# Causal attention started at the end of a scan: queries and keys are projected transposed and prepared inside the scan and inside the attention loop

**Trace summary.** One profiled execution on the slowest core, in us unless ns is written; L12 is line 12 of the kernel. 1 busy time (PEld: TensorE's weight loads), 2 busy tenths in 40 slices (PEclk: granted clock), 3 DMA queues, 4 the chain that ended last, 5 costly groups with the idle time before them and its releaser, 6 DMA issues. The chain is left out here.

```text
span 1153.6 us, 16916 instructions
## 1 busy us (share of the span) xinstructions
PE 821.6 (71%) x5899; PEld 402.6 (35%) x5899; DVE 828.2 (72%) x2741; ACT 673.4 (58%) x1075; POOL 247.7 (21%) x147
## 2 busy tenths in 40 slices
PE   2754677776765258898999989998877565672575
PEld 1311232322323112222222224665664444551364
DVE  6789999999997444342223324454798999999896
ACT  6584545556455358899999994322666555540331
POOL 3036957566661000000000000000140010101000
PEclk7887998989798679999999999999888776775886
DMA  5000000000001554020000000000000000000000
GB/s 211 0 1 0 1 1 0 1 0 0 1 1 37 89 133 58 1 31 1 1 1 1 1 1 1 1 1 1 1 1 2 2 2 2 1 3 1 0 10 27
DMA packets 14119, 18.09 MB, mean 16 GB/s; under 512 B 1118, under 2 KB 12830, under 8 KB 13774
## 3 DMA queue, kind: packets, MB, share of 16 engines
q1 hardware_dynamic: 14030, 16.97, 6.5%
HBM read 12.47 MB, written 4.49 MB: 15 GB/s over the span
## 5 line engine op out<-in xcount | busy, mean ns | idle before, releaser
L1150 ACT ACTIVATE arena<-ps 128x1024 f32<-128x1024 f32 (+3 forms) x320 | 261.0, 921 | 23.7 <-PE ps L1199 19.8
L811 POOL TENSOR_TENSOR arena<-arena 128x1024 f32<-128x1024 f32 x64 | 152.0, 2375 | 83.5 <-DVE arena L454 61.3
L1199 PE MATMUL ps<-arena 128*32 128x512 f32 (+3 forms) x1280 | 151.6, 546 | 9.6 <-DVE arena L1003 5.4
L454 DVE TENSOR_TENSOR_SCAN arena<-ps,arena 128x512 f32<-128x512 f32 x128 | 154.9, 1252 | 0.5 <-ACT ps L567 0.4
L1178 PE MATMUL ps<-arena 51*128 51x512 bf16 (+3 forms) x640 | 101.3, 356 | 45.3 <-ACT arena L1150 21.0
L745 PE MATMUL ps<-arena,pack 128*128 128x512 f32 x256 | 131.3, 637 | 2.7 <-DVE arena L461 2.7
L1003 DVE TENSOR_TENSOR arena<-arena 128x256 f32<-128x256 f32 x128 | 52.5, 424 | 89.9 <-ACT arena L1150 88.1
L567 ACT ACTIVATE ps<-arena 128x512 f32<-128x512 f32 x128 | 86.8, 689 | 38.9 <-DVE arena L454 38.3
L732 PE MATMUL ps<-arena 96*128 96x512 bf16 x128 | 44.2, 430 | 88.7 <-DVE arena L461 77.3
L553 ACT ACTIVATE arena<-ps 128x512 f32<-128x512 f32 x64 | 38.2, 597 | 84.4 <-PE ps L732 84.4
L1178 PEld LDWEIGHTS ps<-arena 51*128 51x128 bf16 x640 | 26.0, 93 | 166.7 <-ACT arena L1150 141.8
(11 more groups left out here) (300 smaller groups left out, 1598.9 us busy)
## 6 DMA issues: line engine op xcount, KB each, us to landing
arena<-k_parts_dram SPq DMA_DIRECT2D x48, 64.0 KB
arena<-q_parts_dram SPq DMA_DIRECT2D x48, 64.0 KB
pack<-in_pack_dram SPq DMA_DIRECT2D x1, 1600.0 KB, 9.5
q_parts_dram<-arena SPq DMA_DIRECT2D x4, 384.0 KB, 4.8
k_parts_dram<-arena SPq DMA_DIRECT2D x4, 384.0 KB, 7.5
pack<-in_pack_dram SPq DMA_DIRECT2D x1, 1238.5 KB, 12.0
out_dram<-x SPq DMA_DIRECT2D x4, 256.0 KB, 2.3
pack<-in_pack_dram SPq DMA_DIRECT2D x1, 833.5 KB, 5.0
```

Of the source, the lines that this page charges most:

```text
L454: v.tensor_tensor_scan(states[:, it % 2, hf, :], bank(DECAY_BANK + hf), inflow[:, it % 2, hf * TC:(hf + 1) * TC], first, ALU.mult, ALU.add ...
L811: g.tensor_tensor(inflow[:, it % 2, :].rearrange("p (a t) -> p a t", a=2), du[:, :, c * TC:(c + 1) * TC], b_wide[:, it % 2, :].unsqueeze(1 ...
L1150: s.activation(probs[:, k % 4, :, q0:CH], b[:, :, q0:CH], ACT.Exp, scale=HD ** -0.5)\
L1199: i = pe.matmul(ps[32 * hh:32 * hh + VW, ACC_BANK * 512 + q0:(ACC_BANK + 1) * 512], vp[:, kt, at:at + VW], probs[:, (2 * n + hh // 2) % 4, ...
```

**Old kernel.**

| what | value |
|---|---|
| time, median of 3 | 1155.51 us (1150.42 to 1156.17) |
| profiled execution: time, span | 1155.39 us, 1153.6 us |
| busy share PE, DVE, ACT, POOL | 71%, 72%, 58%, 21% |
| mean granted TensorE clock | 0.863 |

**Reference program.**

```python
# the scan, and its output
def step(state, inp):
    dA, dBu, c = inp
    state = dA * state + dBu
    y = jnp.einsum('bdn,bn->bd', state, c)
    return (state, y)
...
y = jnp.transpose(ys, (1, 0, 2)) + u * D
y = y * _silu(res)
return y @ out_proj_w.T + x_copy
...
# attention, on the layer's next normalised input
h = _rms(x, n1_w)
heads = lambda w_: (h @ w_.T).reshape(B, T, HEADS, HD).transpose(0, 2, 1, 3)
q = _rms(heads(wq), qn_w)
k = _rms(heads(wk), kn_w)
v = heads(wv)
scores = jnp.einsum('bhqd,bhkd->bhqk', q, k) * HD ** (-0.5)
causal = jnp.tril(jnp.ones((T, T), bool))
scores = jnp.where(causal[None, None], scores, -jnp.inf)
attn = jax.nn.softmax(scores, axis=-1)
ao = jnp.einsum('bhqk,bhkd->bhqd', attn, v).transpose(0, 2, 1, 3).reshape(B, T, C) @ wo.T
```

**Modification.** Queries and keys are now projected with channels on the partitions (weights as the stationary operand), so the transposes fall away. The mean square of a head is a product with a block matrix of ones, and its root is taken as exp(-0.5 ln). A chunk takes five uses ("slots") of one PSUM bank: query, its squares' sums, key, its sums, values. Chunks 0 and 1 take them in the iterations of scan chunks 2 and 3; chunk 0 is also split there, by GpSimd and ScalarE. Chunk 1 is split by VectorE in the first attention units; chunks 2 and 3 take their slots, roots and splits inside units of query chunks 0 to 2. The finishing work of scan chunk 3 moves into the first units too. Each chunk has its own stacks of rows, some in space of weight packs whose loading (packs 3 and 4) moves behind. The kernel's seldom-used branch for large weights becomes a second copy of the attention loop; for TensorE the expert part stands in both copies. Of the old functions, the lines that go are left out below.

```diff
+            range_vector(v, chain)
+            chain(v.tensor_reduce(silu_b[:, 1, 0:HEADS], ident.rearrange("p (h d) -> p h d", d=HD), AX.X, ALU.add))
+            v.tensor_copy(head_ones.rearrange("p (h d) -> p h d", d=HD),
+                          silu_b[:, 1, 0:HEADS].unsqueeze(2).to_broadcast([P, HEADS, HD])).then_inc(sem("head_ones_made"), 1)
+            v.memset(eps_heads[:, :], 1.1920929e-07).then_inc(sem("head_ones_made"), 1)
...
-            last = NCH - 1
-            range_vector(v, chain)
-            finish_vector(v, chain, last, GATE_AT)
-            copy_values(v, 0)
-            finish_vector(v, chain, last, X_AT)
-            mean_squares(v, chain, 0)
-            finish_vector(v, chain, last, NORM_AT)
-            unit_heads(v, chain, 0)
-            copy_values(v, 1)
...
+                if c == NCH - 1:
+                    part_scalar(s, n)
+                if c >= 2:
+                    prepare_scalar(s, c - 2, n)
...
+                if c >= 2:
+                    prepare_tensor(pe, c - 2, n)
...
             if n == TURN_AT:
+                if c >= 1:
+                    pe.wait_ge(sem("slot_read"), SLOTS_OF * c)
                 turn_tensor(pe, "b", c, at=OUT_BANK)
...
+                if c == 1 and n < 2:
+                    clear_pool(g, n)
+                if c == NCH - 1:
+                    part_pool(g, n)
...
+        k_stack = [words(arena, at, [SLOTS, CH], BF16) for at in (0, 2048, 12294, 14342)]
+        q_stack = [words(space, at, [SLOTS, CH], BF16)
+                   for space, at in ((packs[4], 0), (arena, 23622), (arena, 25670), (arena, 16390))]
+        vp = [words(space, at, [4, VP])
+              for space, at in ((packs[1], 0), (arena, 30790), (arena, 20486), (arena, 21154))]
+        heads = [words(packs[3], 0, [2, CH]), words(packs[3], 1024, [2, CH]),
+                 words(arena, 18438, [2, CH]), words(arena, 19462, [2, CH])]
+        roots = [words(packs[3], 2048, [2, CH])] * 2 + [words(arena, 27718, [2, CH])] * 2
+        parts = words(packs[0], 2, [2, 3, CH], BF16)
...
+        def slot_ready(engine, c, slot):
+
+            engine.wait_ge(sem("slot_made"), SLOTS_OF * c + slot + 1)
+
+        def copy_values(engine, c):
+
+            slot_ready(engine, c, 4)
+            engine.wait_ge(sem("vp_cleared"), 2 * (c + 1))
+            dst = vp[c][:, :, 0:HEADS * (HD + 1)].rearrange("p t (h d) -> p t h d", d=HD + 1)[:, :, :, 0:HD]
+            return dst, bank(TURN_BANK).rearrange("p (t h d) -> p t h d", t=4, d=HD)
+
...
+        def roots_scalar(s, c, last):
+            r = roots[c][:, :, :].rearrange("p a b -> p (a b)")
+            s.wait_ge(sem("head_ones_made"), 2)
+            if last is None:
+                chain_ln = s.activation(r, r, ACT.Ln, scale=1.0 / HD, bias=eps_heads[:, :])
+                chain_ln.then_inc(sem("qk_logs"), 2)
+            else:
+                s.activation(roots[c][:, 0, :], roots[c][:, 0, :], ACT.Ln, scale=1.0 / HD, bias=eps_heads[:, :])\
+                    .then_inc(sem("qk_logs"), 1)
+                s.activation(roots[c][:, 1, :], last, ACT.Ln, scale=1.0 / HD, bias=eps_heads[:, :])\
+                    .then_inc(sem("slot_read"), 1)
+        def exps_scalar(s, c):
+            r = roots[c][:, :, :].rearrange("p a b -> p (a b)")
+            s.activation(r, r, ACT.Exp, scale=-0.5).then_inc(sem("qk_root"), 1)
+        def prepare_scalar(s, c, n):
+            b = bank(TURN_BANK)
             for side in range(2):
+                if n == 5 + 4 * side:
+                    slot_ready(s, c, 2 * side)
+                    if c > 0:
+                        s.wait_ge(sem("qk_unit"), 2)
+                    s.activation(roots[c][:, side, :], b, ACT.Square).then_inc(sem("qk_squared"), 1)
+                    s.activation(heads[c][:, side, :], b, ACT.Copy, scale=w(("qn", "kn")[side])).then_inc(sem("slot_read"), 1)
+            if n == 7:
+                slot_ready(s, c, 1)
+                s.activation(roots[c][:, 0, :], b, ACT.Copy).then_inc(sem("slot_read"), 1)
+            if n == 11:
+                slot_ready(s, c, 3)
+                s.wait_ge(sem("slot_read"), SLOTS_OF * c + 3)
+                roots_scalar(s, c, b)
+            if n == 13:
+                dst, src = copy_values(s, c)
+                s.activation(dst, src, ACT.Copy).then_inc(sem("slot_read"), 1)
+            if n == 14:
+                s.wait_ge(sem("slot_read"), SLOTS_OF * c + 4)
+                s.wait_ge(sem("qk_logs"), c + 1)
+                exps_scalar(s, c)
+        def part_scalar(s, n):
+            x0 = heads[0][:, :, :]
+            if n == 3:
+                s.wait_ge(sem("qk_unit"), 2)
+                s.activation(parts[:, :, 0, :], x0, ACT.Copy).then_inc(sem("qk_high"), 1)
+            if n == 8:
+                s.wait_ge(sem("qk_rest"), 2)
+                s.activation(parts[:, :, 1, :], x0, ACT.Copy).then_inc(sem("qk_high"), 1)
+        def part_pool(g, n):
+            for side in range(2):
+                o = heads[0][:, side, :]
+                if n == side:
+                    g.wait_ge(sem("qk_root"), 1)
+                    g.tensor_tensor(o, o, roots[0][:, side, :], ALU.mult).then_inc(sem("qk_unit"), 1)
+                if n == 5 + side:
+                    g.wait_ge(sem("qk_high"), 1)
+                    g.tensor_tensor(o, o, parts[:, side, 0, :], ALU.subtract).then_inc(sem("qk_rest"), 1)
+                if n == 9 + side:
+                    g.wait_ge(sem("qk_high"), 2)
+                    g.tensor_tensor(parts[:, side, 2, :], o, parts[:, side, 1, :], ALU.subtract)\
+                        .then_inc(sem("qk_parts_ready"), 1)
+        def split_vector(v, chain, c, step):
+            o, r = heads[c][:, :, :], roots[c][:, :, :]
+            if step == 0:
+                v.wait_ge(sem("qk_root"), c + 1)
+                if c < 2:
+                    chain(v.tensor_tensor(o, o, r, ALU.mult))
+                else:
+                    for side in range(2):
+                        v.scalar_tensor_tensor(o[:, side, :], o[:, side, :], w(("qn", "kn")[side]), r[:, side, :],
+                                               ALU.mult, ALU.mult).then_inc(sem("qk_unit"), 1)
+                    v.wait_ge(sem("qk_unit"), 2 * c)
+            if step == 1:
+                v.wait_ge(sem("parts_stored"), 32 * c)
+                chain(v.tensor_copy(parts[:, :, 0, :], o))
+            if step == 2:
+                chain(v.tensor_tensor(o, o, parts[:, :, 0, :], ALU.subtract))
+            if step == 3:
+                chain(v.tensor_copy(parts[:, :, 1, :], o))
+            if step == 4:
+                v.tensor_tensor(parts[:, :, 2, :], o, parts[:, :, 1, :], ALU.subtract).then_inc(sem("qk_parts_ready"), 2)
+        def slot_vector(v, chain, c, slot):
+            slot_ready(v, c, slot)
+            side = slot // 2
+            if slot == 4:
+                dst, src = copy_values(v, c)
+                v.tensor_copy(dst, src).then_inc(sem("slot_read"), 1)
+            elif slot % 2 == 0:
+                v.tensor_copy(heads[c][:, side, :], bank(TURN_BANK)).then_inc(sem("slot_read"), 1)
+                v.wait_ge(sem("slot_read"), SLOTS_OF * c + slot + 1)
+                v.tensor_tensor(roots[c][:, side, :], heads[c][:, side, :], heads[c][:, side, :], ALU.mult)\
+                    .then_inc(sem("qk_squared"), 1)
+            else:
+                v.tensor_copy(roots[c][:, side, :], bank(TURN_BANK)).then_inc(sem("slot_read"), 1)
+        def slot_tensor(pe, c, slot):
+            side = slot // 2
+            if c < 2 and slot == 0:
+                pe.wait_ge(sem("pack2_loaded"), 16)
+                pe.wait_ge(sem("stats"), NT + 4 * (c + 2))
+            if slot > 0:
+                pe.wait_ge(sem("slot_read"), SLOTS_OF * c + slot)
             cols_ready(pe, "b", c + 1)
+            if slot == 4:
                 for j in range(4):
+                    t = 4 * c + j
+                    i = pe.matmul(bank(TURN_BANK, C, j * C), hT[:, t * P:(t + 1) * P], w("wqkv", 2 * C, 3 * C),
+                                  start=True, stop=True)
+            elif slot % 2 == 0:
+                i = pe.matmul(bank(TURN_BANK), w("wqkv", side * C, side * C + C), hT[:, c * CH:(c + 1) * CH],
+                              start=True, stop=True)
+            else:
+                pe.wait_ge(sem("head_ones_made"), 2)
+                pe.wait_ge(sem("qk_squared"), 2 * c + side + 1)
+                i = pe.matmul(bank(TURN_BANK), head_ones, roots[c][:, side, :], start=True, stop=True)
+            i.then_inc(sem("slot_made"), 1)
+        def prepare_tensor(pe, c, n):
+            if n in (3, 5, 7, 9, 11):
+                slot_tensor(pe, c, (n - 3) // 2)
...
+        SLOT_UNITS = {(0, 1, 3): (2, 0), (0, 2, 3): (2, 1), (1, 0, 6): (2, 2), (1, 0, 7): (2, 3), (1, 1, 6): (2, 4),
+                      (2, 0, 6): (3, 0), (2, 0, 7): (3, 1), (2, 0, 8): (3, 2), (2, 0, 9): (3, 3), (2, 0, 10): (3, 4)}
+        TURN_UNIT = (0, 3, 3)
```

(169 more changed lines are left out.)

211 lines of the change are left out of this document (57 added, 154 removed).

**After the run.** Change in run time: -2.6%.

The kernel took 1125.11 us in the median (1123.2 to 1127.16), against 1155.84 us (1150.42 to 1157.83) before: a ratio of 0.9742, interval 0.9704 to 0.9779. Run again later beside another set of runs of the kernel before, it took 1131.15 us (1123.95 to 1135.6) against 1150.52, a ratio of 0.983, interval 0.9755 to 0.9905. Both say faster, by 19 to 31 us.

A forecast was written before the change was run, and what follows sets the result against it. The prediction took a chain, not an engine, to bound the stretch between scan and attention: 64.7 - 6 - 4 - 10 - 14 = 31 us saved, likeliest time 1124 us, range 1100 to 1146.

The forecast's parts named there:

- the prediction's main step: Between scan and attention: a chain, not an engine, sets 64.7 us, which leaves the path as its work joins paced stages.
- What the scan pays: In the scan: 3 us on each of two chunks, 6 in all, with table loads between decays that VectorE waits for.
- What the first query chunk pays: First query chunk: VectorE splits chunk 1 and finishes scan chunk 3 between masks, costing about 10 us.
- What the later query chunks pay: In attention: preparing chunks 2 and 3 costs 14 us, where ScalarE and TensorE are already busy.
- The roots: Chunks 2 and 3 in attention: two table loads and four 512-column passes on ScalarE, about 5 us each.
- The slots' products and waits on TensorE: Chunks 2 and 3 in attention: products and waits on TensorE cost about 2 us each.
- The restart: Between scan and attention: starting attention's pipeline costs 4 us.
- the risk: Late rows at each of four query chunks add some 57 us, giving about 1180 us; chance of slower 0.06.
- 14.3 us for a chunk's rows: Rows through DRAM: time from a chunk's store to its last load's issue, paid if attention waits for them.

The follow-up runs named there:

- the repeated profile: Profile of the kernel after the change, unaltered, run again as yardstick beside two thinned runs; 1131.15 us, ratio 0.983 to the kernel before.

**Why the prediction was right.**

**The cause of the gain.** The prediction said that the stretch between the scan and attention is bound by a chain and not by an engine, and that its work fits under stages that have a pacing engine already. Before the change this stretch was 64.7 us, from the gating of the last scan chunk to the first exponential, and no engine was busy for much over half of it. After it, 0.4 us. With the same new preparation of the first two chunks moved back behind the scan, the kernel took 1169.65 us, slower than the 1152.39 of the kernel before on the same chip, and from gating to exponential it was 53.2 us again. So the gain is that the preparation of the first two chunks runs under the scan, with the way through DRAM of chunk 0, and the rest under attention; without that overlap, the projection with channels on the partitions and the missing transposes leave no gain. What this new form is worth by itself no run shows. This was the prediction's main step, and it held.

**What the scan pays.** The prediction put 3 us on each of two chunks, for table loads between decays. Measured were 4.4 us (5.3 in a second profile), in two waits of 2.5 us, each behind a logarithm between two table loads of 1.28 us. Mechanism and size were right. With the preparation out of the scan the two waits are gone and the scan took 247.6 us instead of 253.3. The Trainium skill, in "ScalarE: Activation LUTs", section "Table sets: the hidden batching unit", says that one set holds both exp and ln, so that a kernel which uses both needs one load. This kernel's trace differs: each place with logarithms stands between two loads of 1.28 us, one ahead of them and one ahead of the exponential behind them; these are four loads in the scan and four in attention. Which sets they load the trace does not say.

**What the first query chunk pays.** Predicted 10 us for VectorE's split of chunk 1 and its finishing of scan chunk 3 between masks, measured 11.5. In the timeline of the kernel after, the worst place:

```profile
371.57 1.11 DVE L224 TENSOR_SCALAR h<-x,mv,rstd 128x128 f32<-128x128 f32 x4
...
377.02 0.68 DVE L1070 COPY arena<-ps 128x512 f32<-128x512 f32 x1
...
377.85 1.93 PE L1278 MATMUL ps<-arena,pack 128*32 128x512 f32 x8 [4.13 <-DVE arena L1070]
...
379.90 1.09 ACT L1216 ACTIVATE arena<-ps 128x512 f32<-128x512 f32 x2 [5.12 <-PE ps L1278]
```

VectorE normalises, scales, shifts, squares and copies from 371.57 on; only at 377.02 does it copy the finished sums (`L1070`), for which TensorE waited 4.13 us, and ScalarE 5.12 for TensorE. With all these passes on one column the last exponential of that query chunk came 6.4 us sooner, counted from the first, so they are more than half of the term. Up to 2.3 us more go to chunk 2's first two slots, which stand there too and which the prediction had under the later chunks: with the preparation of chunks 2 and 3 left out, the third head group took 10.4 us instead of 12.6. The lower clock's part was not isolated. And with the passes on one column the time did not come back: TensorE then waited 3.4 us for chunk 1's rows, the next query chunk took 69.2 us instead of 65.5, and the last one began 201.5 us after the first exponential, 200.7 with the passes whole.

**What the later query chunks pay.** This term was mis-sized: predicted 14 us, measured 19.0, and 17.4 of these came back when the preparation of chunks 2 and 3 was left out (144.3 us for the two query chunks instead of 161.7). The roots were right, 4.8 us each for a predicted 5; ScalarE in the timeline of the kernel after:

```profile
412.62 1.28 ACT L904 ACT_TABLE_LOAD   x1
413.92 1.15 ACT L904 ACTIVATE arena<-arena,eps_heads 128x1024 f32<-128x1024 f32 x1
415.09 1.28 ACT L915 ACT_TABLE_LOAD   x1
416.38 1.06 ACT L915 ACTIVATE arena<-arena 128x1024 f32<-128x1024 f32 x1
417.35 2.83 ACT L1216 ACTIVATE arena<-ps 128x1024 f32<-128x1024 f32 x3
```

Two loads, a logarithm and an exponential stand between 412.62 and 417.35, in a stage that ScalarE sets. The slots' products and waits on TensorE were put too low: "about 2 us each" stands against about 4 us a chunk, half of what is left of 17.4 when 9.5 for the two roots is taken off. This rest holds VectorE's copies and splits as well, which no run parts from the slots. That much of it passes through TensorE is seen in ScalarE's waits for scores in these two query chunks: 1.4 us before, 6.1 after, 1.8 with the preparation left out. A slot is not only a product: the kernel lets TensorE make the next one only when VectorE, which has masks of its own to do, has copied the last.

**The restart and the risk.** The prediction left 4 us for starting attention's pipeline and it took 0.4, because the first scores run while the gating does. The way in which the kernel would have been slower, rows that come late at each query chunk, some 57 us in all, hardly happened. But the prediction took 14.3 us for a chunk's rows, up to the issue of the last load, and they take longer. With the preparation of chunks 0 and 1 behind the scan, 27.3 us passed from chunk 0's store to its first score. In the changed kernel (store and first score of chunk 0, then of chunk 1):

```profile
324.93 0.38 SPq L1368 DMA_DIRECT2D q_parts_dram<-pack  x1
...
351.39 0.60 PE L1253 MATMUL ps<-pack,arena 51*128 51x512 bf16 x4
...
361.79 0.39 SPq L1368 DMA_DIRECT2D q_parts_dram<-pack  x1
...
390.50 0.38 PE L1253 MATMUL ps<-arena 51*128 51x512 bf16 x2
```

Windows of the same profile, over chunk 0's loads and behind them:

```profile
331.00:338.00 7.00, 3.29 (x15) 1.92 (x14) 4.42 (x5) 6.52 (x11) 2.93 (x2) 1.00 0.56 111
...
345.00:351.40 6.40, 3.91 (x10) 1.37 (x10) 4.38 (x4) 0.87 (x2) 0.00 (x0) 1.00 0.00 0
```

Chunk 0's last row packet ends at 344.4 us, 19.5 us after the store and 7.0 before the first score (21.9 and 4.7 in the repeated profile); chunk 1's at 386.7, 24.9 after the store and 3.8 before its first score. Chunk 2's ends at 455.8, 27.2 after its store, and was late: TensorE waited 1.2 us for it ahead of query chunk 2, though not in the repeated profile. So the margin is a few microseconds, and where the passes ahead of chunk 1's first score were thinned, it was gone.

The misses (scan 1.6 us less, restart 3.6 us less, first query chunk 1.5 us and later ones 5.0 us more) nearly cancel. So that 1124 met 1125.11 so closely is luck; the mechanism is not. The second comparison, 1131.15 us, lies inside the range of 1100 to 1146 too.

**What to carry to other kernels.**

A stretch that a chain sets, and that no engine fills, can come off nearly whole when its work fits under a neighbouring stage, but part of the work is paid for there: 64 us came off and 35 came back, of which 9.5 are two roots on ScalarE in attention and 5.0 waits of VectorE for ScalarE in the scan. Price what is moved by the queue it joins (what waits behind it there), not by its own duration alone. And time a round trip through DRAM from the store to the landing of the last load (20 to 27 us here), not by the issue of the loads (13 to 14).

**What the runs showed of the hardware.**

The 24 row loads of a chunk, 64 KB each, moved 75 to 76 GB/s with 0.57 of the DMA engines busy, for 14 us in which nearly nothing else was transferred; this was in the kernel with the preparation of chunks 0 and 1 behind the scan. In the changed kernel chunk 0's loads moved 111 GB/s from 331 to 338 us, at nearly the same share of 0.56; why the rates differ no run tells. Where a load of 1600 KB ran beside such loads, from 372 to 382 us, the share was 0.95. A row load writes 8 partitions. The Trainium skill, in "DMA: Bandwidth & Descriptors", section "Why a DMA increments its semaphore by 16 and not by 1", says that a transfer is spread over the largest number of engines, up to 16, that divides the slowest dimension of both its source and its destination, which here would be 8. The share of 0.57 is near half of the engines, and so agrees; no run changed the shape of the loads.

In query chunk 0 the granted clock of TensorE fell: 1.00 from 352 to 362 us, 0.66 in the next 10 and 0.73 in the 10 after, with TensorE busy for 6.39 us of the first 10. At 364 to 368 us, right after two stretches of 4 us in which it was busy for 2.2 and 2.1, it stood at 0.50, the lower of the two levels (1.2 GHz). Eight products with the values (`L1278`, 128x512) took 1.06 us in all at 355.36, at a granted clock of 1.00, and 1.94 at 365.97, at 0.50. So the time in which TensorE was held up there was paid for twice, in the wait and in the products after it; how much of the first query chunk's 11.5 us that is, no run told.
